# A recommendation tower: contiguous layout reads, split 64-sample products, turning among dots and layers, first ids alone

### What does this kernel compute?

```python
e = jnp.stack([tbl_f[ids[:, f]] for f in range(32)], axis=1)   # 512 x 32 x 256
dots = jnp.einsum('bnd,bmd->bnm', e, e)
z = dots[:, iu, ju]                                            # i < j: 496
h = jnp.concatenate([z, dense_ctx], axis=1)                    # 512 x 512
h = jnp.maximum(h @ W_top1 + b_top1, 0.0)                      # 512 x 512
h = jnp.maximum(h @ W_top2 + b_top2, 0.0)                      # 512 x 256
y = h @ W_top3                                                 # 512 x 1
```

### Which lines change?

- `pairs` holds the fields outermost and the groups innermost, so that a layout product reads adjacent columns; the copy that fills it now walks the dots with the groups innermost.
- In tiles of 64 samples each product of layers 1 and 2 becomes two, each with half of the weights' columns and half of the output's partitions.
- In TensorE's loop over blocks a block's turning steps are spread: one before the dots, one after each dots, one in the middle of layer 1 and of layer 2, the rest at the block's end. The layers come after the dots, the layout follows its second dots at once. VectorE's order follows.
- The ids of the first picked table are loaded alone and early, the other three after the second part.

```diff
+AHEAD = PICKED_STEPS * 2 // BLOCK_GATHERS
...
-        pairs = [sb(f"pairs{i}", [P, BANK_GROUPS, FIELDS]) for i in range(2)]
+        pairs = [sb(f"pairs{i}", [P, FIELDS, BANK_GROUPS]) for i in range(2)]
...
-        picks_loaded = sem("picks_loaded")
+        picks_loaded = [sem(f"picks_loaded{i}") for i in range(2)]
...
+            def load_picks(first, end):
+                sp.dma_start(picks_sb[:, first:end, :].rearrange("p t s -> p (t s)"),
+                             picks[:, first * SAMPLES:end * SAMPLES].to_broadcast([P, (end - first) * SAMPLES])
+                             ).then_inc(picks_loaded[min(first, 1)], 16)
+
             sp.dma_start(rows_in[:, :], rows).then_inc(rows_loaded, 16)
+            load_picks(0, 1)
             sp.dma_start(row_of_sb[:, :], row_of).then_inc(row_of_loaded, 16)
             load_part(0)
-            sp.dma_start(picks_sb[:, :, :].rearrange("p t s -> p (t s)"),
-                         picks.to_broadcast([P, N_PICKED * SAMPLES])).then_inc(picks_loaded, 16)
             for i in range(1, n_parts):
                 load_part(i)
                 if i == 1:
+                    load_picks(1, N_PICKED)
                     sp.dma_start(kept_sb[:, :], kept).then_inc(kept_loaded, 16)
...
-                columns = pairs[k % 2][:, :, :].rearrange("p g f -> p f g")
...
-                                ident[:, begin:begin + FIELDS], columns[:, first:first + COLS, :],
+                                ident[:, begin:begin + FIELDS], pairs[k % 2][:, first:first + COLS, :],
                                 start=upper, stop=not upper)
                 last_one.then_inc(laid, 1)
+
+            def times(out, weights, ins, t, start, stop):
+
+                split = 2 if TILE_BANKS[t] == 1 else 1
+                wide = P // split
+                for u in range(split):
+                    part = slice(u * wide, (u + 1) * wide)
+                    last_one = nc.tensor.matmul(out[part], weights[:, part], ins, start=start, stop=stop)
+                return last_one
...
-                    last_one = nc.tensor.matmul(h1_out(t, n), w1_sb[:, c, n * P:(n + 1) * P],
-                                                z[t % 2][:, c, 0:tile_samples(t)], start=(c == 0), stop=(c == COLS - 1))
+                    last_one = times(h1_out(t, n), w1_sb[:, c, n * P:(n + 1) * P], z[t % 2][:, c, 0:tile_samples(t)],
+                                     t, c == 0, c == COLS - 1)
...
-            ahead = PICKED_STEPS * 2 // BLOCK_GATHERS
+            turning = iter(range(step, len(STEPS)))
+
+            def turn_next(b):
+
+                for i in turning:
+                    turn(i)
+                    return STEPS[i + 1][1] <= (b + 1) * BLOCK_GATHERS if i + 1 < len(STEPS) else False
+
             done = 0
-            for b in range(ahead, BLOCKS):
-                middle = b * BLOCK_GATHERS + BLOCK_GATHERS // 2
-                while step < len(STEPS) and STEPS[step][1] <= middle:
-                    turn(step)
-                    step += 1
-                for t in range(TILES):
-
-                    end = (FIRST_BANK[t] + TILE_BANKS[t]) * BANK_BLOCKS
-                    if b == end + 1 and t < last:
-                        for n in range(n1):
-                            layer1(t, n)
-                    if b == end + 2 and t < last - 1:
-                        for n in range(n2):
-                            layer2(t, n, all_chunks)
-                    if b == end + 3 and t < last - 1:
-                        layer3(t)
+            for b in range(AHEAD, BLOCKS):
+                turn_next(b)
 
                 for _ in range(2 if done < b - 1 else 1):
                     dots(done)
                     done += 1
-                    if done % BANK_BLOCKS == 1 and done > 1 and done < b:
+                    more = turn_next(b)
+                    if done % BANK_BLOCKS == 0:
                         lay_out(done // BANK_BLOCKS - 1)
+                for t in range(last):
+
+                    end = (FIRST_BANK[t] + TILE_BANKS[t]) * BANK_BLOCKS
+                    if b == end + 3 and t < last - 1:
+                        layer3(t)
+                    if b == end + 2 and t < last - 1:
+                        layer2(t, 0, all_chunks)
+                        more = more and turn_next(b)
+                        layer2(t, 1, all_chunks)
+                    if b == end + 1:
+                        for n in range(n1):
+                            if n == n1 // 2:
+                                more = more and turn_next(b)
+                            layer1(t, n)
                 if b == BLOCKS - 1:
+                    turn_next(b)
                     for n in range(n2):
                         layer2(last - 1, n, all_chunks)
-                    while step < len(STEPS) - 2:
-                        turn(step)
-                        step += 1
+                    turn_next(b)
                     layer3(last - 1)
-                while step < len(STEPS) and STEPS[step][1] <= (b + 1) * BLOCK_GATHERS:
-                    turn(step)
-                    step += 1
-                if done == b and done % BANK_BLOCKS == 0:
-                    lay_out(done // BANK_BLOCKS - 1)
+                    turn_next(b)
+                while more and b < BLOCKS - 1:
+                    more = turn_next(b)
             dots(BLOCKS - 1)
             lay_out(BANKS - 1)
...
-                mask = kept_sb[:, :].rearrange("p (g f) -> p g f", g=1).to_broadcast([P, BLOCK_GROUPS, FIELDS])
+                mask = kept_sb[:, :].rearrange("p (f g) -> p f g", g=1).to_broadcast([P, FIELDS, BLOCK_GROUPS])
                 nc.vector.copy_predicated(
-                    pairs[k % 2][:, half * BLOCK_GROUPS:(half + 1) * BLOCK_GROUPS, :], mask,
-                    dots_ps[b % 2][:, 0:BLOCK_GROUPS * FIELDS].rearrange("p (g f) -> p g f", f=FIELDS)
+                    pairs[k % 2][:, :, half * BLOCK_GROUPS:(half + 1) * BLOCK_GROUPS], mask,
+                    dots_ps[b % 2][:, 0:BLOCK_GROUPS * FIELDS].rearrange("p (g f) -> p f g", f=FIELDS)
                 ).then_inc(pairs_ready, 1)
```

More of the change, by code:

```diff
@@ L319, in layer2 @@
                         pe.wait_ge(h1_ready, before1(t) + c + 1)
-                    last_one = nc.tensor.matmul(h2_out(t, n), w2_sb[:, c, n * P:(n + 1) * P],
-                                                h1[:, c, 0:tile_samples(t)], start=(c == 0), stop=(c == n1 - 1))
+                    last_one = times(h2_out(t, n), w2_sb[:, c, n * P:(n + 1) * P], h1[:, c, 0:tile_samples(t)],
+                                     t, c == 0, c == n1 - 1)
                 if chunks[-1] == n1 - 1:
@@ L434, in one_hot @@
                 t, c = divmod(i, CHUNKS)
+                if (t, c) == (1, 0):
+                    dve.wait_ge(picks_loaded[1], 16)
                 if i >= HOT_SLOTS:
@@ L503, in _ @@
             dve.wait_ge(row_of_loaded, 16)
-            dve.wait_ge(picks_loaded, 16)
+            dve.wait_ge(picks_loaded[0], 16)
             for at in range(PART_CHUNKS):
@@ L534, in _ @@
                     done += 1
-                    if done % BANK_BLOCKS == 1 and done > 1 and done < b:
+                    if done % BANK_BLOCKS == 0:
                         add_dense(done // BANK_BLOCKS - 1)
+                for t in range(last):
+                    end = (FIRST_BANK[t] + TILE_BANKS[t]) * BANK_BLOCKS
+                    if b == end + 3 and t < last - 1:
+                        store_y(t)
+                    if b == end + 2 and t < last - 1:
+                        relu2(t)
+                    if b == end + 1:
+                        relu1(t)
                 if b == BLOCKS - 1:
@@ L539, in _ @@
                     store_y(last - 1)
-                if done == b and done % BANK_BLOCKS == 0:
-                    add_dense(done // BANK_BLOCKS - 1)
             keep_pairs(BLOCKS - 1)
```

### What did one profiled run look like?

The page is one execution under the profiler, slowest core; times in us unless marked ns, Lnnn a source line. Parts: engine busy times, 40 slices in busy tenths (PEclk is TensorE's granted clock), DMA queues, the critical chain, the costliest instruction groups (busy, mean ns, idle before and its releaser), DMA issues.

```text
span 171.7 us, 6865 instructions
## 1 busy us (share of the span) xinstructions
PE 137.1 (80%) x3172; PEld 118.2 (69%) x3172; DVE 45.9 (27%) x103; ACT 50.6 (29%) x128; POOL 112.6 (66%) x118
## 2 busy tenths in 40 slices
PE   0019999999981965999996699997769969899785
PEld 0017878888871855997875598895558858597684
DVE  2063776666320210212211102121110212113122
ACT  2220274958450210324224230422414042302000
POOL 4787776778877775577777777777777777740000
PEclk9999999999998589999999669999969999999998
DMA  3987676533698333133333334343333434330000
GB/s 93 275 318 219 206 219 213 187 95 92 214 407 292 107 108 114 39 121 97 116 105 112 109 101 117 95 121 100 106 115 98 120 95 116 101 95 4 4 4 0
DMA packets 7998, 22.55 MB, mean 131 GB/s; under 512 B 2849, under 2 KB 2849, under 8 KB 7714
## 3 DMA queue, kind: packets, MB, share of 16 engines
q0 software_dynamic: 5376, 14.69, 28.5%
q1 hardware_dynamic: 2594, 7.43, 13.6%
HBM read 22.11 MB, written 0.00 MB: 129 GB/s over the span
## 4 chain that ended last, share of the span: by engine, by line
PE 71%; issue 10%; DMA 8%; POOL 3%; DVE 3%; ACT 2%; SPq 1%; ACTq 0%; DVEq 0%
PE turned_ps L238 15%; PE dots_ps L273 15%; PE dots_ps L254 10%; PE h_ps L254 9%; PE laid_ps L292 8%; PE h_ps L309 7%; PE h_ps L320 5%; DMA picks_sb<-picks 4%; DMA x<-tables,rows_sb 4%; POOL x L224 3%; ACT xt L399 2%; PE h_ps L329 1%; PE turned_ps L309 1%; DVE hot L438 1%; ACT xt L413 1%
## 5 line engine op out<-in xcount | busy, mean ns | idle before, releaser
L224 POOL DMA_INDIRECT x<-tables,rows_sb x112 | 111.9, 999 | 38.9 <-issue 28.6
L399 ACT COPY xt<-turned_ps 128x256 f32<-128x256 f32 x112 | 34.7, 383 | 82.0 <-PE turned_ps L238 82.0
L238 PE MATMUL turned_ps<-ident,x 128*128 128x128 f32 x224 | 35.7, 303 | 4.1 <-DMA x<-tables,rows_sb 2.4
L273 PE MATMUL dots_ps<-xt 128*32 128x32 f32 x2048 | 27.9, 203 | 13.6 <-issue 11.7
L273 PEld LDWEIGHTS dots_ps<-xt 128*32 128x32 f32 x2048 | 23.6, 113 | 18.3 <-issue 15.0
L238 PEld LDWEIGHTS turned_ps<-ident,x 128*128 128x128 f32 x224 | 27.6, 154 | 9.0 <-DMA x<-tables,rows_sb 3.1
L254 PE MATMUL dots_ps<-hot,high 128*128 128x512 f32 x32 | 14.1, 440 | 12.2 <-DVE low L444 12.2
L438 DVE TENSOR_SCALAR hot<-picks_sb,row_of_sb 128x512 fp32r<-128x512 int16 x32 | 15.0, 491 | 17.0 <-PE dots_ps L254 7.5
L454 DVE COPY_PREDICATED pairs<-kept_sb,dots_ps 128x256 f32<-128x256 int32 x16 | 7.1, 446 | 40.0 <-PE dots_ps L273 32.8
L292 PE MATMUL laid_ps<-pairs,ident 128*32 128x64 f32 x512 | 16.1, 289 | 2.0 <-issue 1.4
L309 PE MATMUL h_ps<-z,loads 128*128 128x128 f32 (+1 forms) x136 | 16.2, 275 | 0.6 <-issue 0.6
(11 more groups left out here) (32 smaller groups left out, 56.4 us busy)
## 6 DMA issues: line engine op xcount, KB each, us to landing
loads<-picked SPq DMA_DIRECT2D x8, 512.0 KB, 4.0
x<-tables,rows_sb POOLq DMA_INDIRECT x112, 2.8
dense_sb<-dense SPq DMA_DIRECT2D x1, 1024.0 KB, 4.9
loads<-w SPq DMA_DIRECT2D x1, 1024.0 KB
picks_sb<-picks SPq DMA_DIRECT2D x1, 512.0 KB, 7.1
loads<-w SPq DMA_DIRECT2D x1, 512.0 KB
rows_in<-rows SPq DMA_DIRECT2D x1, 59.5 KB, 1.9
row_of_sb<-row_of SPq DMA_DIRECT2D x1, 4.0 KB, 1.7
```

Source lines behind the costliest of these rows:

```text
L224: nc.gpsimd.indirect_dma_start(x[:, g % X_SLOTS, :], None, tables, bass.IndirectOffsetOnAxis(rows_sb[:, g:g + 1], 0)).then_inc(gathered[g ...
L238: last_one = nc.tensor.transpose(turned_ps[i % 2][:, to:to + P], x[:, g % X_SLOTS, h * P:(h + 1) * P], ident[:, UPPER:])
L273: last_one = nc.tensor.matmul(dots_ps[b % 2][s * FIELDS:(s + 1) * FIELDS, g * FIELDS:(g + 1) * FIELDS], ins, ins, start=(h == 0), stop=(h ...
L399: last_one = nc.scalar.copy(xt[:, :, b * BLOCK:(b + 1) * BLOCK, o * QUAD:(o + 1) * QUAD], source.rearrange("p (h s f) -> p h s f", h=HALVE ...
```

### What were the times without the change?

| what | value |
|---|---|
| time, median of 3 runs | 173.18 us (171.62 to 173.44) |
| the profiled execution's own time | 173.56 us |
| its span | 171.7 us |
| TensorE matmul busy | 137.1 us (80%) |
| GpSimd busy | 112.6 us (66%) |
| ScalarE busy | 50.6 us (29%) |
| VectorE busy | 45.9 us (27%) |
| chain that ended last | PE 71%, issue 10%, DMA 8%, POOL 3%, DVE 3%, ACT 2% |
| granted TensorE clock, mean | 0.947 |

### What did the forecast say?

The prediction took GpSimd's gathers to pace the kernel, with a TensorE and VectorE tail behind the last one. Savings of 3.0 (gathers), 2.5 (waiting dots) and 3.2 us (tail), 8.7 us off 173.2 us, gave 164.5 us, range 161.5 to 168.5.

### What happened to the run time?

The kernel now needs 4.6% less time.

The changed kernel takes 166.11 us (median of 4 runs, 163.82 to 166.86) against 173.06 us before; the ratio is 0.9538, with a 95% interval of 0.9428 to 0.9649. Runs of the changed kernel lie up to 3 us apart, so the parts are weighed by the traces, and times are told with their intervals. A median is that of all runs, while a ratio leaves out the slow ones, over 1.5% above the fastest of their kernel, and is taken to runs of the kernel before that were made with them. The profiled execution took 166.33 us, of which 164.5 us are the span (before: 173.56 and 171.7).

The account below looks back on a forecast made before the run.

Parts of the forecast that it names:

- Gathers: GpSimd's gathers, which pace the kernel: they end near 149.5 us instead of 152.35 us, 3.0 us saved.
- Both terms: Gathers: earlier picking removes the short first wait for turning, about 0.9 us; spread turning removes most of 2.5 us at 70 us.
- the 8.6 us of waits for turning: GpSimd: of the gap between about 140 us needed and the gathers' run from 3.2 to 152.4 us, 8.6 us are such waits.
- Earlier picking: Kernel start: a quarter of the picks lands some 3 us earlier, picking starts 2 to 3 us earlier, gathers gain about 0.9 us.
- The dots' wait behind the last gather: Tail: last dots wait because TensorE is busy with tile 3; earlier turns and shorter tile 3 products save 2.5 us.
- the dots should follow about 4 us behind the last gather: Tail: last dots start about 4 us after the last gather; before, 159.17 us against a gather end of 152.35 us.
- The last tile's layers: Tail: two half products side by side come near 60 ns, saving 2.5 us in the last tile's layers.
- The 122 ns of the forecast: Layer products of 64 columns: 122 ns a record, no less than 112 ns for 128 columns, so the weights bound them.
- The last layout: Tail: the last layout, 1.98 us for 64 records, loses 0.7 us when it reads adjacent columns.
- Layout and layers in the middle of the span give nothing.: Middle of the span: layout and layers there are off the path, so changing them gains nothing.
- The strongest way to the other side: Fixed turns hold TensorE for gathers not landed, dots and layers pile up, backlog reaches the tail: 175 us; slower 0.02.
- The total: Whole kernel: 3.0 from gathers, 2.5 from waiting dots, 3.2 from the tail, 8.7 us off 173.2 us.

### Why was the prediction right, and where its steps were not?

The prediction was 164.5 us with a range of 161.5 to 168.5; 166.11 us was measured. The main cause is in two halves of equal size. The gathers no longer wait for slots, so the last one ends 3.60 us earlier; and the work behind the last gather shrank by 3.60 us, mostly in the last two tiles of 64 samples. That slots are the mechanism of the first half is shown by the kernel before with 20 slots instead of 16, its work and order untouched: it took 169.17 us (beside 173.79 us), its last gather ended 4.47 us earlier (3.4 us of that are the two waits that went), its span was 4.5 us shorter, and the stretches behind the last gather stayed as they were to 0.04 us. That the split products carry much of the second half is shown by the changed kernel with whole products: 171.92 us, the last tile's layers 6.63 us instead of 3.76 us.

- **Gathers, 3.0 us forecast, 3.60 us measured.** Both terms held. The first wait for turning was 0.9 us (with all ids loaded at once the gathers ended 0.92 us later), and the wait at 70 us was 2.5 us (with the old order of TensorE's work put back 1.35 us of waiting came back, and with 20 slots beside it none). One reading on the way was off: of the 8.6 us of waits for turning, 17 times 0.30 us are already in the 140 us that 112 gathers need, and only 3.5 us belong to the gap. Most of the rest of the gap is gathers longer than 0.95 us (112 of them are busy for 111.9 us).
- **Earlier picking, 2 to 3 us forecast.** The first product came 2.38 us earlier, and only 0.9 us of that reached the gathers, as forecast. The first product now waits for the first part of a picked table, which lands at 7.43 us, and no longer for the ids.
- **The dots' wait behind the last gather, 2.5 us forecast, 1.54 us measured.** The step that failed is "the dots should follow about 4 us behind the last gather"; they follow 5.28 us behind it. TensorE is still not free when the last rows land: the last turning starts at 153.12 us, behind tile 3's second layer, which ran from 151.91 us. The term was mis-sized, in the right direction. Nor did it follow from its own step: dots at 4 us instead of 6.82 us would save 2.8 us, not 2.5 us.
- **The last tile's layers, 2.5 us forecast, 2.58 us measured.** Whole products of 64 columns take 112 ns a record, halves 58 ns a pair. (The 122 ns of the forecast is the timeline's 1.95 us for 16 records; the chain has 1.79 us for them, before and with whole products put back.) The Trainium skill, "TensorEngine Tiling (Array Packing)", Theoretical Speedup, puts twofold tiling at up to 2x; the trace agrees, at 1.9x.
- **The last layout, 0.7 us forecast, 0.6 us saved in its records, and then lost.** The adjacent columns do what was forecast: with whole products the layout runs through in 1.10 us, 0.88 us less than before. In the changed kernel the layout's 64 records fell from 1.98 us to 1.39 us, but an idle of 1.15 us stands between the 18th and the 19th, so the layers start 0.56 us later behind the layout's start than before. The prediction had no term for such an idle; it is why the stretch from the last dots to the end gained 2.06 us, not 3.2 us.
- **"Layout and layers in the middle of the span give nothing."** This step stays open. With the strided reading put back alone the kernel took 169.47 us, but the intervals of the two ratios overlap (0.9497 to 0.9877, and 0.9428 to 0.9649). In the execution profiled, of 170.39 us, gathers waited 2.33 us at 80 us and 1.58 us at 89 us, and the last one ended at 151.02 us instead of 148.75 us. The turning in front of the first wait was 3.06 us late; 0.87 us of that is a layout, the rest is mostly idles of TensorE and layer products at a granted clock of 0.62. So work in the middle can reach the end by making turning late; that the layout does so by itself is not shown.
- **The strongest way to the other side**, turns at fixed places that hold TensorE and make slots late, did not come: no gather waited longer than 0.30 us.
- **The total** is nearer than its terms. The span fell by 7.2 us where the terms made 8.7 us: 0.6 us more from the gathers, 1.0 us less from the waiting dots and 1.1 us less from the tail. That the gathers' surplus covered part of what the others lacked is luck.

The parts are not additive. Undone one at a time, they lengthen the profiled span by 4.1 us (layout reading), 3.3 us (split products), 2.9 us (order) and 1.9 us (ids), 12.2 us in all for a gain of 7.2 us. Each figure is one execution against one, and executions of one kernel lie 3 us apart and more. Part of that is scatter in the clock and in TensorE's idles: with the ids in one load, about 1 us came from a stretch at a granted clock of 0.57, and with the order undone about 1.5 us from the tail at 0.50.

### What carries over to other kernels?

Where a producer of steady pace fills a ring of slots, as GpSimd does here, more slots can do the work of a better order of the consumer: the old order waited 1.65 us for a slot with 16 slots, and no longer than 0.3 us with 20. So before work is reordered, look at the longest single wait for a slot and try a deeper ring: four slots more in the kernel before, in place of no longer used ids, gave 4.5 us of span by two changed lines, 3.4 us of it from the two waits that went. Then shorten what stands behind the last item, where nothing hides it, and check that the new chain has no new idle in it.

### What did the runs show that was not expected?

TensorE stands still at evenly spaced instructions. The kernel after, timeline of TensorE, at the starts that follow an idle ("issue" is a wait for nothing that the profile shows):

```profile
54.77 1.71 PE L280 MATMUL dots_ps<-xt 128*32 128x32 f32 x99 [3.12 <-issue]
...
66.21 0.74 PE L280 MATMUL dots_ps<-xt 128*32 128x32 f32 x50 [1.19 <-issue]
...
73.75 2.05 PE L310 MATMUL h_ps<-z,loads 128*128 128x128 f32 x16 [1.52 <-issue]
...
139.33 0.39 PE L280 MATMUL dots_ps<-xt 128*32 128x32 f32 x23 [1.69 <-issue]
```

Counting matmul records along the timeline, the first three stand behind 341, 722 and 976 of them: 3 x 127 and 2 x 127 apart. With a weight load beside each matmul that is 254 instructions. The page's instruction queue moved 0.43 MB in 26 transfers, about 16.5 KB each. The times of these transfers in the trace bear it out: transfers landed at 53.38, 64.88, 72.34 and 137.95 us, and the four idles above ended 1.3 to 1.4 us after. So the idles fit the loading of instructions in blocks, where records of some 10 ns (the dots) use up a block faster than the next one comes; this was read from the traces and not tested by a run of its own. Nine such idles, of 0.4 us and more, make 11.5 us in the kernel after. The Trainium skill, "Runtime: NRT & Kernel Launch", Instruction fetch mechanics, has blocks of 256 instructions and calls the crossing mostly hidden. The spacing agrees; hidden it is not here, with idles up to 3.12 us after and 3.77 us before. The 1.15 us in the last layout is one of them: a transfer landed at 156.32 us, 1.2 us before it ended. It stands behind the same 18 records in the runs with layout reading, order or ids undone (0.91, 1.16 and 0.87 us). With whole products, 48 records fewer stand ahead of the layout, and the idle, of 0.30 us, falls behind it. So by the counts the split's additional instructions moved a block's edge into the layout.

The clock's lower level can fall into the tail: with the order undone, 32 records took 1.71 us at a granted clock of 0.50, and 0.93 us at 1.00 in the changed kernel.
